# Seven-product pairs of an FFN on TensorE: neighbouring pairs interleaved, three sets of banks, means loaded twice

**Profiler page.** How to read it: one execution, slowest core, us unless ns; L and a number is a source line. 1 busy time by engine, 2 the same in 40 slices (tenths; PEclk the granted TensorE clock), 3 DMA queues, 4 the chain that set the end, 5 groups by cost and what they waited for, 6 DMA issues and landing times.

```text
span 269.7 us, 2830 instructions
## 1 busy us (share of the span) xinstructions
PE 245.3 (91%) x1078; PEld 199.9 (74%) x1078; DVE 179.4 (67%) x219; ACT 135.3 (50%) x184; POOL 1.2 (0%) x5
## 2 busy tenths in 40 slices
PE   7999989599898988969899898994999999999995
PEld 7898868387676866858677686883888888888883
DVE  5997978972848539687988989849816335353043
ACT  5389947869675694664446445555023213312000
POOL 1000000000000000000000000000000000000000
PEclk9999999899999999988999999999799999999999
DMA  6999062454040362016124040001700000000034
GB/s 196 409 409 396 32 237 79 134 177 156 0 158 12 143 219 92 2 57 254 56 99 158 5 152 1 2 0 37 274 0 0 2 0 0 0 2 0 0 125 188
DMA packets 10173, 28.75 MB, mean 107 GB/s; under 512 B 1072, under 2 KB 1584, under 8 KB 10160
## 3 DMA queue, kind: packets, MB, share of 16 engines
q1 hardware_dynamic: 10160, 28.58, 29.2%
HBM read 26.48 MB, written 2.10 MB: 106 GB/s over the span
## 4 chain that ended last, share of the span: by engine, by line
PE 44%; issue 5%; DVE 5%; ACT 2%
PE psum L434 10%; PE psum L436 10%; PE psum L435 10%; PE psum L386 5%; PE psum L388 5%; PE psum L390 5%; DVE w_low L823 2%; ACT w_high L562 1%; DVE scratch L831 1%; DVE scratch L839 1%; ACT scratch L586 1%; DVE scratch L769 0%; DVE scratch L992 0%; PE psum L313 0%
## 5 line engine op out<-in xcount | busy, mean ns | idle before, releaser
L386 PE MATMUL psum<-y_high,w_high 128*128 128x512 f32 x154 | 62.0, 403 | 11.0 <-DVE scratch L839 6.0
L388 PE MATMUL psum<-y_low,w_high 128*128 128x512 f32 x154 | 60.8, 395 | 0.0
L390 PE MATMUL psum<-y_high,w_low 128*128 128x512 f32 x154 | 60.7, 394 | 0.0
L434 PE MATMUL psum<-w_high,y_high 128*128 128x512 f32 x112 | 44.3, 396 | 3.9 <-issue 3.9
L386 PEld LDWEIGHTS psum<-y_high,w_high 128*128 128x128 f32 x154 | 29.3, 190 | 21.2 <-DVE scratch L839 8.3
L435 PE MATMUL psum<-w_low,y_high 128*128 128x512 f32 x112 | 44.1, 394 | 0.0
L436 PE MATMUL psum<-w_high,y_low 128*128 128x512 f32 x112 | 44.1, 394 | 0.0
L863 DVE TENSOR_TENSOR y_low<-hidden,y_high 128x1024 fp32r<-128x1024 f32 x14 | 16.9, 1222 | 31.2 <-ACT y_high L612 31.2
L612 ACT CAST y_high<-hidden 128x1024 fp32r<-128x1024 f32 x14 | 14.4, 1053 | 43.0 <-PE psum L436 43.0
L390 PEld LDWEIGHTS psum<-y_high,w_low 128*128 128x128 f32 x154 | 29.4, 191 | 6.4
L388 PEld LDWEIGHTS psum<-y_low,w_high 128*128 128x128 f32 x154 | 29.3, 190 | 5.7
(11 more groups left out here) (91 smaller groups left out, 304.9 us busy)
## 6 DMA issues: line engine op xcount, KB each, us to landing
ring<-in_m SPq DMA_DIRECT2D x20, 512.0 KB, 4.8
scratch<-in_w SPq DMA_DIRECT2D x14, 512.0 KB, 3.7
hidden<-in_w SPq DMA_DIRECT2D x6, 512.0 KB, 13.1
hidden<-in_x SPq DMA_DIRECT2D x2, 1024.0 KB, 7.2
scratch<-in_x SPq DMA_DIRECT2D x1, 2048.0 KB, 9.2
out<-scratch SPq DMA_DIRECT2D x8, 256.0 KB, 2.1
hidden<-in_cond_w SPq DMA_DIRECT2D x1, 256.0 KB, 2.7
ring<-in_m SPq DMA_DIRECT2D x1, 256.0 KB, 15.2
```

The costliest lines, as they stand in the source:

```text
L386: nc.tensor.matmul(dst, w_high[:, q % 2, n], y_high[:, b + k, :], start=start and k == 0, stop=False, skip_group_check=True)
L388: nc.tensor.matmul(dst, w_high[:, q % 2, n], y_low[:, b + k, :], start=False, stop=False, skip_group_check=True)
L390: last = nc.tensor.matmul(dst, w_low[:, q % 2, n], y_high[:, b + k, :], start=False, stop=(k == 1), skip_group_check=True)
L434: nc.tensor.matmul(dst, h_high, w_high[:, w_set, m], start=start, stop=False)
```

**Old kernel.**

- time, median of 3: 272.54 us (271.3 to 272.97)
- profiled execution, its own time: 271.52 us
- its span: 269.7 us
- TensorE matmul busy: 245.3 us (91%)
- VectorE busy: 179.4 us (67%)
- ScalarE busy: 135.3 us (50%)
- mean granted TensorE clock: 0.981
- DMA, share of 16 engines' span: 29.2%

**Task.**

```python
W = weights[condition]                       # 16 candidates of 32x32, one per batch row
h0 = einsum('bct,bcd->bdt', x, W)            # x: (32, 32, 512), so 1024 rows of 512

def binary_diff_weight(w, base):             # for each of w1, w2, w3
    d = w - base
    return base + mean(abs(d)) * sign(d)     # a mean over the whole matrix

gate = h0 @ W1.T                             # 512 -> 1792
up   = h0 @ W3.T
out  = x + (silu(gate) * up) @ W2.T          # 1792 -> 512
```

**Patch.** TensorE no longer does the products of one pair in a row. In a step it alternates: p1 of pair q, p7 of q-1, p5 of q, p2 of q-1, p6 of q, p4 of q-1, p3 of q. For this the a and b banks rotate over three pairs and the c bank over two, the kept parts have two buffers, and the unsummed weight parts have three of their own. Direct products of pair 2 stand between the first products of pair 3. The first products of the contraction stand between the last products of pair 13, and the bank order of its outputs changes. The products that form the mean come a step earlier and write to a c bank.

The means of w3 and w2 are loaded twice: once beside the weight into a staging buffer, for the difference, and once into the ring, for forming the weight. The ring has 7 slots, four of which are used again. The sign buffer has 14 slots.

In the mixing stage ScalarE places the odd blocks and VectorE the even ones. TensorE's warm-up is 26 small products in place of 12 small and 10 larger ones. The four sums of activations for the scheme (t) are spread over VectorE's order rather than done in a row ahead of the first coefficient.

```diff
-            def seven(q):
-                i = nth(q)
-                a, b, c = (psum[:, at, :] for at in SETS[i % 2])
...
-                product(a, q, A11, B11, True).then_inc(p1_summed, 1)
...
-                product(c, q, S1, T1, True).then_inc(p5_summed, 1)
-                if q in (PAIRS - 1, 2 * PAIRS - 1):
+            def first_step(q):
+
+                p1(q)
+                second_pair(1)
+                p5(q)
+                second_pair(2)
+                p6(q)
+                second_pair(3)
+                p3(q)
+
+            def step(q):
+
+                p1(q)
+                p7(q - 1)
+                p5(q)
+                p2(q - 1)
+                p6(q)
+                p4(q - 1)
+                if q in (PAIRS - 2, 2 * PAIRS - 2):
                     mean(q // PAIRS + 1, PAIRS)
-                pe.wait_ge(p1_forked, i + 1)
-                product(b, q, S2, T2, False).then_inc(p6_summed, 1)
-                pe.wait_ge(p5_kept, i + 1)
-                product(c, q, S4, B22, False).then_inc(p3_summed, 1)
-                pe.wait_ge(u2_kept, i + 1)
-                product(b, q, S3, T3, False).then_inc(p7_summed, 1)
-                product(a, q, A12, B21, False)
-                pe.wait_ge(c22_ready, i + 1)
...
-                product(b, q, A22, T4, False).then_inc(p4_summed, 1)
+                p3(q)
...
+            last_pair = SEVEN[-1]
+            p7(last_pair)
+            begin(0, (0, 1))
+            p2(last_pair)
+            begin(0, (2, 3))
+            p4(last_pair)
+            begin(0, (4, 5))
+            begin(1, (0, 1, 2, 3, 4, 5))
+            begin(0, (6, 7))
+            begin(1, (6, 7))
```

VectorE's order in the steps, after (its work for a pair is the same as before):

```diff
+            first, second = ABSORBED
+            for q in SEVEN[1:]:
+                c12(q - 1)
+                if q in (PAIRS - 1, 2 * PAIRS - 1):
+                    coefficient(q // PAIRS + 1, PAIRS)
+                full(q + 1)
+                if q in first:
+                    absorb(first[q])
+                if q + 1 in SEVEN:
+                    sums(q + 1)
+                c22(q - 1)
+                plain_low(q + 1)
...
+                if q - 1 >= PAIRS:
+                    times_crossed(q - 1)
+                if q + 1 in SEVEN:
+                    sums_low(q + 1)
+                else:
+                    hidden_low(0)
+                    hidden_low(1)
+                if q in second:
+                    absorb(second[q])
+                if q - 1 >= PAIRS:
                     times_straight(q - 1)
```

The second load of the means:

```diff
+                sp.dma_start(stage[r % 2][0], w[:, pair]).then_inc(stream_in[r % 2], 16)
+                sp.dma_start(stage[r % 2][1], m[:, pair]).then_inc(stream_in[r % 2], 16)
+
+            def reload(q):
...
+                sp.wait_ge(plain_low_ready, before - 1)
+                if before in SEVEN:
+                    sp.wait_ge(sums_ready, 3 * (nth(before) + 1))
+                sp.dma_start(slot(q), m[:, pair]).then_inc(reload_in[i % RELOADS], 16)
```

More of the change, by code:

```diff
@@ L45, in adaln_ffn @@
     SEVEN = [q for q in range(1, 2 * PAIRS) if q not in CLASSIC]
-    A12, A11, A22, S3, S1, S2, S4 = range(7)
-    PARTS = 7
+    A12, A11, A22 = range(3)
+    S3, S1, S2, S4 = range(4)
     PLAIN = 3 * QUAD
@@ L90, in adaln_ffn @@
         at += GROUPS * HIDDEN
+        abs_of = [hidden[:, at - i * PAIR:at - (i - 1) * PAIR] for i in (1, 2)]
         mix_diag = hidden[:, at:at + GROUPS * P].rearrange("p (g n) -> p g n", g=GROUPS)
-        abs_of = [hidden[:, at + 2 * i * PAIR:at + (2 * i + 1) * PAIR] for i in range(2)]
         at += GROUPS * P
@@ L100, in adaln_ffn @@
         LEFT = CANDIDATES // 2 * HG * C
-        left = [ring[:, PAIRS * PAIR + half * LEFT:][:, 0:LEFT]
+        left = [scratch[:, half * LEFT:(half + 1) * LEFT]
                 .rearrange("p (s g d) -> p s g d", s=CANDIDATES // 2, g=HG) for half in range(2)]
-        assert LEFT == PAIR
+        early_sign_of = [buf[:].rearrange("p s n -> p (s n)")[:, 0:UNIT] for buf in (plain_w_high, plain_w_low)]
         y_full = scratch[:].rearrange("p (b t) -> p b t", b=2 * KT)
         result = scratch[:].rearrange("p (g t) -> p g t", g=GROUPS)
-        comb = scratch[:, 2 * PAIR:3 * PAIR]
-        KEPT = 3 * PAIR
+        quarter = [scratch[:, i * PAIR:(i + 1) * PAIR] for i in range(4)]
+        kept_of = [quarter[i].rearrange("p (a t) -> p a t", a=2) for i in (2, 0)]
+        comb = quarter[3]
+        stage = [(ring[:, 0:PAIR], ring[:, PAIR:2 * PAIR]), (quarter[1], ring[:, 2 * PAIR:3 * PAIR])]
         psum = ctx.enter_context(nc.psum_tensor("psum", [P, 8, 512], F32))
@@ L124, in adaln_ffn @@
         stream_in = [sem(f"stream_in{i}") for i in range(2)]
+        reload_in = [sem(f"reload_in{i}") for i in range(RELOADS)]
         residual_in = sem("residual_in")
@@ L228, in adaln_ffn, with bank_a, bank_b, banks_ab @@
         GATE_SEVEN = sum(q < PAIRS for q in SEVEN)
+        def bank_a(q):
+            return psum[:, AB_BANKS[nth(q) % 3], :]
+        def bank_b(q):
+            return psum[:, AB_BANKS[nth(q) % 3] + 1, :]
+        def banks_ab(q):
+            return psum[:, AB_BANKS[nth(q) % 3]:AB_BANKS[nth(q) % 3] + 2, :]
+        def bank_c(q):
+            return psum[:, C_BANKS[nth(q) % 2], :]
+        def plain_parts(buf, q):
+            if q in SEVEN:
+                return buf[1][:, nth(q) % 3, :]
+            return buf[0][:, q % 2, :]
+        HIGH, LOW = (w_high, plain_w_high), (w_low, plain_w_low)
         block = ctx.enter_context(nc.Block())
@@ L270, in _, with staged @@
             m2_flat = m2.rearrange("p u n -> p (u n)")
[L271 to L274, removed]
+            def staged(r):
+                w, m = (w3_flat, m3_flat) if r < PAIRS else (w2_flat, m2_flat)
+                pair = slice(r % PAIRS * PAIR, (r % PAIRS + 1) * PAIR)
+                if r == 0:
+                    sp.wait_ge(early_low_ready, 2)
+                    sp.wait_ge(first_low_ready, 3)
+                elif r == 1:
+                    sp.wait_ge(t_added, 1)
+                    sp.wait_ge(plain_low_ready, 1)
+                else:
+                    sp.wait_ge(sign_done, r - 1)
+                    sp.wait_ge(abs_done, r - 1)
+                sp.dma_start(stage[r % 2][0], w[:, pair]).then_inc(stream_in[r % 2], 16)
+                sp.dma_start(stage[r % 2][1], m[:, pair]).then_inc(stream_in[r % 2], 16)
+            def reload(q):
+                m = m3_flat if q < 2 * PAIRS else m2_flat
+                pair = slice(q % PAIRS * PAIR, (q % PAIRS + 1) * PAIR)
+                i = q - PAIRS
+                before = q - RELOADS
+                sp.wait_ge(plain_low_ready, before - 1)
+                if before in SEVEN:
+                    sp.wait_ge(sums_ready, 3 * (nth(before) + 1))
+                sp.dma_start(slot(q), m[:, pair]).then_inc(reload_in[i % RELOADS], 16)
+            for r in range(5):
+                staged(r)
+            reload(PAIRS)
+            for i in range(5, 2 * PAIRS):
+                staged(i)
+                reload(i + 3)
+            for q in range(2 * PAIRS + 3, 3 * PAIRS):
+                reload(q)
             sp.wait_ge(abs_done, 2 * PAIRS)
@@ L289, in _ @@
         def _(pe):
-            pe.wait_ge(const_ready, 2)
+            pe.wait_ge(const_ready, 1)
             for _ in range(WARM_UP):
                 nc.tensor.matmul(psum[:, MEAN_BANK, 0:P], mean_of[:], mean_of[:], start=True, stop=True)
[L293 to L296, removed]
             for g in range(GROUPS):
-                pe.wait_ge(mix_ready, (g // HG + 1) * PER_GROUP)
+                pe.wait_ge(even_placed, (g // HG + 1) * PER_GROUP // 2)
+                pe.wait_ge(odd_placed, (g // HG + 1) * PER_GROUP // 2)
                 pe.wait_ge(x_loaded[g // HG], 16)
@@ L310, in mean @@
                     pe.wait_ge(w1_abs_act, ACT_SUMS)
+                    bank = psum[:, MEAN_BANK, 0:parts]
                 else:
                     pe.wait_ge(abs_done, phase * PAIRS)
-                nc.tensor.matmul(psum[:, MEAN_BANK, 0:parts], mean_of[:], abs_sum[:, phase, 0:parts],
-                                 start=True, stop=True).then_inc(mean_summed, 1)
+                    last = phase * PAIRS - 1
+                    pe.wait_ge(c12_ready, nth(last) - 1)
+                    bank = bank_c(last)[:, 0:parts]
+                nc.tensor.matmul(bank, mean_of[:], abs_sum[:, phase, 0:parts], start=True, stop=True)\
+                  .then_inc(mean_summed, 1)
             def whole(dst, w_set, column, half):
@@ L372, in first_pair, with second_pair, product, of_plain @@
                         last.then_inc(classic_summed, 1)
[L374 to L381, removed]
+            def second_pair(group):
+                t, half = group // 2, group % 2
+                if group == 0:
+                    pe.wait_ge(plain_low_ready, 1)
+                if half == 0:
+                    pe.wait_ge(classic_drained, 1 + t)
+                whole(psum[:, STEP_BANKS[t] + half, :], 0, t * UNIT, half).then_inc(classic_summed, 1)
```

(209 more changed lines are left out.)

289 lines of the change are left out of this document (138 added, 151 removed).

**Estimate beforehand.** The prediction took TensorE to bound the kernel, busy 245.3 of 269.7 us. Its terms summed as 10.5 + 2 + 2.5 + 0.5 = 15.5 us saved, giving 257 us, with a range of 251 to 266.

**After the run.** Change in run time: -3.2%.

| | before | after |
|---|---|---|
| time, median | 272.75 us (271.3 to 273.19, 4 runs) | 263.55 us (262.76 to 263.99, 4 runs) |
| ratio | | 0.9677, 95% interval 0.9638 to 0.9716 |
| span of the profiled execution | 269.7 us | 261.0 us |
| TensorE idle from 70 to 200 us | 14.3 us | 7.0 us |
| mean granted TensorE clock | 0.981 | 0.980 |

The account below looks back on a forecast made before the run.

Parts of the forecast that it names:

- The mechanism: TensorE, busy 245.3 of 269.7 us, bounds the kernel; its idle time and lower-clock stretches can go, 15.5 us in all.
- The gap before the contraction: TensorE's 3.9 us stop until pair 13 is done; starting the contraction inside pair 13 was to fill it.
- the second load of the means is off the path: Loading the means twice adds about 7 MB on DMA queues 29% busy, and was put at no cost.
- 10 to 11 of the 14.3 us idle between 70 and 200 us: TensorE's idle time there, mostly once-a-pair waits for VectorE, was to shrink by 10 to 11 us through interleaving.
- its rival: VectorE's or ScalarE's fixed order makes TensorE wait 1.5 us more per step over 11 steps: about 289 us; slower, chance 0.09.
- 2 us at pair 2's start: Of TensorE's 3.3 us idle at 45 to 59 us, interleaving pairs 2 and 3 and spreading t sums gives back 2.
- 2.5 us from the clock: Three stretches of lower granted TensorE clock cost about 5 us; about half, 2.5 us, was to go.
- 0.5 us from mixing on two engines: In the mixing stage, sharing the work between two engines was to give perhaps 0.5 us.
- VectorE would be 96% busy and leave some idle time: In the up pairs VectorE limits the gain, 96% busy if TensorE's gaps closed; the remaining idle time was allowed for.

**Why the prediction was right in direction and too large by 6.3 us.**

**The mechanism held in the main.** The prediction said that TensorE bounds the kernel and that the time to be won is in its stops: once a pair for VectorE to read the sum of the product p7 (this reading is c22), and once before the contraction. The main cause of the 9.2 us is that TensorE stands still less. Of the 8.7 us between the two profiled executions, 4.9 us are shorter waits: from pair 1 on they fell from 18.2 to 13.3 us, although two new ones of 6.2 and 2.7 us came. Another 1.5 us are fewer slow restarts and small gaps; a restart costs 0.27 us beside the wait (at 131 us before, starts lie 1.36 us apart across a wait of 0.97 us and the next 0.34 us, where each is 0.23 us without a stop). The c22 waits fell from 10.4 to 4.0 us, and those at pair 2's start (3.3 us) and before the contraction (3.9 us) went wholly.

What the interleaving itself does was measured: with TensorE's old order put back for pairs 5 to 13 in the new kernel, and c22 read earlier to suit it, the time rose by 3.3 us, to 266.84 us. So it is about a third of the net gain. No stop for c22 came back in that kernel either; 4.4 us of waits for ScalarE's copies stood in their place. The rest of the gain comes with the orders of the other engines, the extra banks and buffers and the front, which weren't undone one by one. VectorE's order alone doesn't give it: in the kernel before, reading c22 earlier took its waits from 10.4 to 0.6 us and gave 1.4 us, since 8.4 us of waits then stood at ScalarE's copy of the product p1. A fitting order of ScalarE beside it, without interleaving, was not run.

**The gap before the contraction closed, but not for the reason given.** The prediction read the 3.9 us as a dependency, that the first activations can't be formed until pair 13 is done, and let contraction products inside pair 13 fill them. They can be formed earlier: in the kernel before, with VectorE's order alone changed so that the first low part comes ahead of the last up results, the gap was 0.4 us. And with the contraction products put behind pair 13 in the changed kernel the time was 264.24 us, the same, and TensorE didn't stop there. The gap was one of VectorE's order: this part of the gain came, but by another way than the one forecast. It was luck too that 1.5 us of restarts and small gaps and 1.4 us of an earlier start of pair 1, which the sum didn't name, made the miss smaller.

**The step that failed: the second load of the means is off the path.** The means of w3 and w2 are loaded a second time, into staging buffers. The prediction put this load at nothing by the share of the DMA queues in use (29%). It is the largest single cost found: without that load (the difference is then taken against what the staging buffer held) the kernel took 257.0 us, 6.6 us less. The share was the wrong thing to look at. The staging buffers are two, a stage can be loaded again only after ScalarE has used it, and one queue issues everything in order, so three loads of 512 KB now stand in each step's chain, the staged two (weight and mean) behind the wait of the reload, the load of a mean into the ring. VectorE waited 12.2 us for staged means, 6.1 us of it in the up steps, just ahead of c22. Issuing the staged loads ahead of the reload made the kernel 2.9 us faster (260.63 us). What holds the other 3.7 us was not separated.

**10 to 11 of the 14.3 us idle between 70 and 200 us.** 7.3 us went. Of the other 7.0 us, the second load holds most in the up pairs (waits for c22 fell to 0.3 us without it), and 2.7 us are the wait for the mean of w3: its products now come a step earlier, in the same step as the last absolute values that they need. The prediction didn't look at that move.

**A stop of 6.2 us at pair 4's first product, not foreseen as such.** The prediction named it in its rival, that a fixed order tied across pairs makes TensorE wait, but as a cost in every step. It came once: ScalarE does seven tasks ahead of the silu of pair 2 that frees the banks. With the silu moved forward this stop fell to 0.8 us, but the kernel was only 1.1 us faster (262.45 us), which isn't clear of noise: TensorE then stopped for 5.6 us at the fourth t sum (a sum of activations that p4 needs).

**2 us at pair 2's start.** The 3.3 us stop there, for a silu of pair 1, went, but the 6.2 us stop is again one for a silu, that of pair 2. From 45 to 70 us the waits of TensorE rose from 3.9 to 6.2 us, so this term as a whole came out as a loss of 2.4 us.

**2.5 us from the clock.** The mean granted clock is 0.980 after 0.981. The low stretches moved with the stops: the old ones began at 52, 120 and 188 us, the new ones at 66 us, inside the 6.2 us stop, and at 94 us, behind the wait for the mean. As part of them falls into the wait, products lost 3.8 us to them instead of 4.8 us. The term was 1.0 us.

**0.5 us from mixing on two engines.** None: the first base product starts at 16.81 us after 16.69 us. The 1.4 us by which pair 1 starts sooner came later: VectorE forms the first coefficient at 33.54 us after 34.94 us, as the t sums no longer stand ahead of it.

**VectorE would be 96% busy and leave some idle time.** It does an up step in 9.3 us when it is fed, against TensorE's 9.5 us. It is about as full as forecast, but that fullness wasn't the limit: without the second load 0.3 us of the c22 waits stayed.

**What to carry to other kernels.**

The share of DMA time in use says nothing of a load in a chain: ask which buffer it fills, what frees that buffer, and what stands ahead of it in the issuing queue. When one engine's work is interleaved over two units to hide handovers, the fixed orders of the others can become the next limit, as ScalarE's did here: follow the first steps of the new order by hand, where buffers aren't rotating yet. Before a gap is read as a dependency, look whether it is only the order of the engine that fills it: moving one task cut the 3.9 us here to 0.4 us. And take a stop for gone only when the time has followed, since here stops of 10.4 and 3.9 us together, and one of 6.2 us, were all but removed for 1.4 and 1.1 us.

**What the hardware showed that was not expected.**

Fewer stops didn't give a higher mean clock: the time at the lower clock was 10.2 us in the profiled execution of both kernels (three stretches of 3.4 us before; one of 6.8 and one of 3.4 us after). Stops of about 2 us stood just ahead of some of these stretches (2.11 us at 119 us before, 2.73 us at 93 us after), while one of 1.74 us at 124 us after had none. With c22 read early in the kernel before, four stops of 1.9 to 2.1 us had such a stretch beside them in two cases (at 93 and 107 us) and none in two (at 81 and 131 us). Which of two like stops costs clock was not found out.
